# Edge tables of a graph network built inside an expert stage instead of in a stage of their own

### Which function is being tuned?

```python
edge_index = jnp.stack([src, dst])                    # dst is sorted
x = x + _L0_gnn_ref(_layernorm(x, axis=-1), edge_weight, src, dst)
x = x + _L0_ffn_ref(_layernorm(x, axis=-1)[None], ...)[0]
x = x + _L1_gnn_ref(_layernorm(x, axis=-1), edge_index, ...)
...
def _L0_ffn_ref(h, gate_w, gate_b, w1, b1, w2, b2):
    ...
    hmid = jax.nn.relu(jnp.einsum('ecd,edf->ecf', buf, w1) + b1[:, None, :])
    ybuf = jnp.einsum('ecf,efd->ecd', hmid, w2) + b2[:, None, :]
    ...
    y = jnp.nan_to_num(y, nan=0.0, posinf=10000.0, neginf=-10000.0)
def _L1_gnn_ref(x, edge_index, W, a_left, a_right):
    ...
    e_max = segment_max(e, dst, num_segments=N)
    e_exp = jnp.exp(e - e_max[dst])
    denom = segment_sum(e_exp, dst, num_segments=N)
    out = segment_sum(Wh[src] * alpha[:, :, None], dst, num_segments=N)
```

### What does the change do?

The stage `edge_tables` is dropped. A class `EdgeTables` has its steps in pieces, and `experts_by_room` calls the pieces at the beginning of chosen experts (VectorE, GpSimd) or between blocks of the up product (TensorE). A table for 7168 blocks of 14 edges takes the place of the count of all edges: one-hot matrices of the first destination of each block are summed up, and the number of blocks that begin below a node gives the block that holds the node's first edge. One indirect read per node (49 reads of 128 rows with 14 numbers) fetches that block from a copy of the destinations in DRAM, and a comparison and a sum give the place in it. The degree is the difference of neighbouring first edges. Some arrays become bf16. The loops over the experts, which had two bodies in a hardware loop and two outside, are written out eight times on all engines. The parts not shown (blanks, scans, chunk numbers) do the operations of before on the same shapes.

```diff
-def edge_tables(nc, g):
-
...
+class EdgeTables:
+
+
+    BLOCKS = NC // 2
+
+    def __init__(self, nc, g, ph, spare):
+        self.nc, self.g = nc, g
...
+    def load(self, sp):
+        g, around = self.g, self.around
+        dst, src, full = g.dst_dram, g.src_dram, NC - 1
+        e0 = full * CH
+        sp.wait_ge(self.blank, 2)
...
+        sp.dma_start(g.src_idx[LP:LP + 1, full * J:full * J + LR], dram_view(src, e0 + LP * J, [[J, 1], [1, LR]])).then_inc(self.s_in, 16)
+        sp.wait_ge(self.cast, 1)
+        sp.dma_start(g.dst_blocks.rearrange("(p c) j -> p (c j)", p=P), self.dstf[:, :]).then_inc(self.kept, 16)
+
...
+    def look_up(self, gp, tiles):
+        gp.wait_ge(self.kept, 16)
+        gp.wait_ge(self.listed, 1)
+        for t in tiles:
+            gp.indirect_dma_start(self.found[:, t, :], None, self.g.dst_blocks, bass.IndirectOffsetOnAxis(self.block_i[:, t:t + 1], 0)).then_inc(self.looked_up, 16)
+
+    def hots(self, dv, h):
+        V, n = self.nc.vector, self.BLOCKS
+        part = slice(h * n, (h + 1) * n)
+        if h:
+            dv.wait_ge(self.hot_used, h)
+        V.tensor_tensor(self.hot_lo[:, :, :], self.iota_b[:, :].unsqueeze(1).to_broadcast([P, n, P]),
+                        self.lo[:, part].unsqueeze(2).to_broadcast([P, n, P]), ALU.is_equal).then_inc(self.hot, 1)
+        V.tensor_tensor(self.hot_hi[:, :, :], self.iota_b[:, 0:NT].unsqueeze(1).to_broadcast([P, n, NT]),
+                        self.hi[:, part].unsqueeze(2).to_broadcast([P, n, NT]), ALU.is_equal).then_inc(self.hot, 1)
+
...
+    def histogram(self, dv):
+        V, ch, around = self.nc.vector, self.ch, self.around
+        dv.wait_ge(self.d_in, 5 * 16)
+        ch.do(V.tensor_copy(self.begins[:, :], around[:, :, 1]), wait=False)
+        V.tensor_copy(self.dstf[:, :].rearrange("p (c j) -> p c j", j=J), around[:, :, 1:J + 1]).then_inc(self.cast, 1)
+        dv.wait_ge(self.ops, ch.n)
+        ch.do(V.tensor_scalar(self.hi_i[:, :], self.begins[:, :], 7, None, ALU.arith_shift_right), wait=False)
+        ch.do(V.tensor_scalar(self.lo_i[:, :], self.begins[:, :], P - 1, None, ALU.bitwise_and))
+        ch.do(V.tensor_copy(self.hi[:, :], self.hi_i[:, :]), wait=False)
+        ch.do(V.tensor_copy(self.lo[:, :], self.lo_i[:, :]))
+        self.hots(dv, 0)
+        ch.do(V.tensor_tensor(self.start[:, :, :], around[:, :, 1:J + 1], around[:, :, 0:J], ALU.not_equal), wait=False)
+        ch.do(V.tensor_tensor(self.start_next[:, :, :], around[:, :, 2:J + 2], around[:, :, 1:J + 1], ALU.not_equal), wait=False)
+        self.hots(dv, 1)
+
...
+    def list_blocks(self, dv):
+        V, ch = self.nc.vector, self.ch
+        dv.wait_ge(self.numbers, 1)
+        ch.do(V.tensor_copy(self.node[:, :], self.node_i[:, :]), wait=False)
+        dv.wait_ge(self.below_done, 1)
+        ch.do(V.tensor_scalar(self.block[:, :], self.p_below, -1.0, 0.0, ALU.add, ALU.max))
...
-                def hots(c, s):
-                    dv.wait_ge(hot_free, c + 1)
-                    nc.vector.tensor_tensor(hot_lo[:, s, :, :], iota_b[:, :].unsqueeze(1).to_broadcast([P, J, P]),
-                                            lo[:, bass.ds(c, 1), :].rearrange("p a j -> p (a j)").unsqueeze(2).to_broadcast([P, J, P]), ALU.is_equal).then_inc(hot, 1)
-                    nc.vector.tensor_tensor(hot_hi[:, s, :, :], iota_b[:, 0:NT].unsqueeze(1).to_broadcast([P, J, NT]),
-                                            hi[:, bass.ds(c, 1), :].rearrange("p a j -> p (a j)").unsqueeze(2).to_broadcast([P, J, NT]), ALU.is_equal).then_inc(hot, 1)
...
+    def bounds(self, dv):
+        V, ch, g = self.nc.vector, self.ch, self.g
+        dv.wait_ge(self.looked_up, 16 * NT)
+        ch.do(V.memset(self.low[:, NT:NT + 1], float(EP)), wait=False)
+        ch.do(V.tensor_tensor(self.found, self.found, self.node[:, :].unsqueeze(2).to_broadcast([P, NT, J]), ALU.is_lt))
+        ch.do(V.tensor_reduce(out=self.rest_of[:, :], in_=self.found, axis=AX.X, op=ALU.add))
+        ch.do(V.scalar_tensor_tensor(out=self.low[:, 0:NT], in0=self.block[:, :], scalar=float(J), in1=self.rest_of[:, :], op0=ALU.mult, op1=ALU.add))
+        V.sem_inc(self.low_ready, 1)
+
...
+        dv.wait_ge(self.next_done, 1)
+        ch.do(V.tensor_tensor(g.deg[:, :], self.p_next, self.low[:, 0:NT], ALU.subtract))
+        ch.do(V.tensor_scalar(g.no_edges[:, :], g.deg[:, :], 0.0, None, ALU.is_equal))
+        ch.do(V.scalar_tensor_tensor(out=rest, in0=g.no_edges[:, :], scalar=2.0 * EP, in1=rest, op0=ALU.mult, op1=ALU.add))
+        ch.do(V.tensor_copy(g.first_edge[:, :], rest))
+
+    def count(self, pe, h):
+        mm, n = self.nc.tensor.matmul, self.BLOCKS
+        if h == 0:
+            mm(self.p_hist, self.zero_b[:, 0:NT], self.zero_b[:, :], start=True, stop=False, skip_group_check=True)
+        pe.wait_ge(self.hot, 2 * (h + 1))
+        for j in range(n):
+            last = mm(self.p_hist, self.hot_hi[:, j, :], self.hot_lo[:, j, :], start=False, stop=(h == 1 and j == n - 1), skip_group_check=True)
+        last.then_inc(self.hist_done if h else self.hot_used, 1)
+
...
+    def next_low(self, pe):
+        mm, slide = self.nc.tensor.matmul, self.g.slide
+        pe.wait_ge(self.rs_ready, 1)
+        pe.wait_ge(self.low_ready, 1)
+        mm(self.p_next, slide[:, P + 1:2 * P + 1], self.low[:, 0:NT], start=True, stop=False)
+        mm(self.p_next, slide[:, 1:P + 1], self.low[:, 1:NT + 1], start=False, stop=True).then_inc(self.next_done, 1)
...
 
-        def all_experts(eng, body):
-            body(0, 0)
-            with eng.Fori(0, E // 2 - 1) as i:
-                body(2 * i + 1, 1)
-                body(2 * i + 2, 0)
-            body(E - 1, 1)
-        final = lambda e: isinstance(e, int) and e == E - 1
-        starting = lambda e: isinstance(e, int) and e == 0
+        edges = EdgeTables(nc, g, ph, spare[:, (HB + 4) * ROOM:(NT * (D + 16))])
+        looked = (0, 0, 0, 0, 13, 25, 37, NT, NT)
+
+        def all_experts(body):
+            for e in range(E):
+                body(e, e % 2)
+        final = lambda e: e == E - 1
+        starting = lambda e: e == 0
 
         with nc.Block() as block:
...
                 rows(0)
+                edges.load(sp)
...
                         wt.load(sp, e + 1, 1 - s)
-                all_experts(sp, expert)
+                all_experts(expert)
+                edges.store(sp)
...
+                        if e == 0 and b == 3:
+                            edges.count(pe, 0)
+                        if e == 0 and b == HB - 1:
+                            edges.count(pe, 1)
+                        if e == 1 and b == 2:
+                            edges.offset(pe)
+                        if e == 1 and b == HB - 1:
+                            edges.turn(pe)
+                        if e == 4 and b == 2:
+                            edges.turn_resets(pe)
+                        if e == E - 1 and b == 4:
+                            edges.next_low(pe)
...
-                all_experts(pe, expert)
+                all_experts(expert)
...
+                edges.number(gp)
...
+                    if looked[e + 1] > looked[e]:
+                        edges.look_up(gp, range(looked[e], looked[e + 1]))
...
+                edges.blanks(dv)
...
                 def expert(e, s):
+                    if e == 0:
+                        edges.histogram(dv)
+                    if e == 1:
+                        edges.before_each(dv)
+                    if e == 2:
+                        edges.list_blocks(dv)
+                        edges.chunks(dv)
+                    if e == 3:
+                        edges.scans(dv)
+                    if e == 5:
+                        edges.reset_values(dv)
+                    if e == E - 1:
+                        edges.bounds(dv)
                     take(e, s, 0)
                     for t in range(1, RT):
                         take(e, s, t)
                         clean(e, t - 1)
                     clean(e, RT - 1)
-                all_experts(dv, expert)
+                all_experts(expert)
...
@@ -3244,7 +3334,6 @@
     constants(nc, g)
     l0_gnn(nc, g)
     l0_ffn(nc, g, a)
-    edge_tables(nc, g)
 
     gat_table(nc, g, "t1", a["L1_gnn_W"], a["L1_gnn_a_left"], a["L1_gnn_a_right"], 8, D, True, g.table, g.inject8, True)
     gather_pass(nc, g, "g1", g.table, D, 8, g.inject8)
```

More of the change, by code:

```diff
@@ new lines, with store, number, blanks @@
+class EdgeTables:
+    BLOCKS = NC // 2
+    def __init__(self, nc, g, ph, spare):
+        self.nc, self.g = nc, g
+        self.around = ph.sb("around", [P, NC, J + 2], I32)
+        self.dstf = ph.sb("dstf", [P, NC * J])
+        self.start, self.start_next, self.not_first, self.not_last, self.seen, self.seen_b, self.tmp = (
+            ph.sb(n, [P, NC, J], BF16) for n in ("start", "start_next", "not_first", "not_last", "seen", "seen_b", "edge_tmp"))
+        self.iota_b, self.zero_b = ph.sb("iota_b", [P, P], BF16), ph.sb("zero_b", [P, P], BF16)
```

(174 more changed lines are left out.)

171 lines of the change are left out of this document (removed).

### Where does the old version spend its time?

One profiled execution on the slowest core, in us unless ns is written; L12 is line 12 of the kernel. 1 busy time (PEld: TensorE's weight loads), 2 busy tenths in 40 slices (PEclk: granted clock), 3 DMA queues, 4 the chain that ended last, 5 costly groups with the idle time before them and its releaser, 6 DMA issues. The chain is left out here.

```text
span 8455.0 us, 95969 instructions
## 1 busy us (share of the span) xinstructions
PE 5326.7 (63%) x21240; PEld 4010.7 (47%) x21241; DVE 3826.2 (45%) x8776; ACT 3303.8 (39%) x7876; POOL 4630.5 (55%) x4854
## 2 busy tenths in 40 slices
PE   3269945777744555578943444556767577666796
PEld 2156634454433444456643333434545455445664
DVE  5643385777771000064440000256666566666544
ACT  0043303444424333335533333334444344444453
POOL 5021104777736777704417777677776677773143
PEclk8569956777767777769965555567777777777698
DMA  2131112444423333321121111134443344442313
GB/s 59 62 150 60 60 37 72 117 117 117 116 69 101 104 104 104 104 83 58 63 82 27 26 26 26 42 104 110 110 110 96 92 111 111 111 111 66 111 63 129
DMA packets 393415, 722.47 MB, mean 85 GB/s; under 512 B 115620, under 2 KB 250886, under 8 KB 389890
## 3 DMA queue, kind: packets, MB, share of 16 engines
q0 software_dynamic: 208976, 508.82, 22.1%
q1 hardware_dynamic: 174454, 170.25, 6.5%
q10 hardware_dynamic: 9532, 39.01, 1.1%
HBM read 600.41 MB, written 123.13 MB: 86 GB/s over the span
## 5 line engine op out<-in xcount | busy, mean ns | idle before, releaser
L717 POOL DMA_INDIRECT g_rows<-table,src_idx x2352 | 2237.8, 951 | 717.7 <-issue 717.4
L992 PE MATMUL g_p_win<-g_rows,g_hot 128*128 128x264 f32 (+1 forms) x4704 | 1523.3, 482 | 45.4 <-issue 41.6
L992 PEld LDWEIGHTS g_p_win<-g_rows,g_hot 128*128 128x128 f32 x4704 | 1083.9, 242 | 312.4 <-issue 93.0
L882 ACT ACTIVATE g_hot<-iota,near 128x128 f32<-128x128 f32 x2352 | 721.2, 386 | 445.0 <-PE g_p_win L992 392.8
L717 POOL DMA_INDIRECT g2p_rows<-rows,src_idx x784 | 751.2, 958 | 239.0 <-issue 239.0
L717 POOL DMA_INDIRECT gcnp_rows<-table,src_idx x784 | 750.1, 957 | 239.2 <-issue 239.2
L798 DVE TENSOR_TENSOR g_rows<-g_rows,g_p_w 128x1792 f32<-128x1792 f32 x336 | 679.1, 2021 | 27.0 <-ACT g_rows L910 2.7
L949 PE MATMUL g_p_turn<-slide,g_a 128*8 128x128 f32 (+1 forms) x168 | 61.0, 363 | 725.1 <-DVE g_a L757 725.1
L901 ACT ACTIVATE g_resets_f<-fwd_reset 128x112 f32 (+3 forms) x168 | 54.9, 327 | 1167.1 <-DVE g_b L769 1057.1
L805 DVE TENSOR_TENSOR agg<-agg,g2p_p_out 128x256 f32 x112 | 42.1, 417 | 960.7 <-PE g2p_p_out L954 960.7
L805 DVE TENSOR_TENSOR agg<-agg,gcnp_p_out 128x64 f32 x112 | 20.3, 221 | 975.8 <-PE gcnp_p_out L954 975.5
(11 more groups left out here) (783 smaller groups left out, 11244.1 us busy)
## 6 DMA issues: line engine op xcount, KB each, us to landing
g_rows<-table,src_idx POOLq DMA_INDIRECT x2352
c_row<-back SPq DMA_DIRECT2D x35, 896.0 KB, 7.4
back<-agg ACTq DMA_DIRECT2D x7, 1792.0 KB, 34.2
g_inj<-inject SPq DMA_DIRECT2D x56, 224.0 KB
g2p_rows<-rows,src_idx POOLq DMA_INDIRECT x784
rows<-r_row SPq DMA_DIRECT2D x98, 128.0 KB, 3.9
gcnp_rows<-table,src_idx POOLq DMA_INDIRECT x784
table<-agg SPq DMA_DIRECT2D x24, 520.0 KB, 3.0
```

The source lines that it names most:

```text
L717: gp.indirect_dma_start(rows[:, s, j, 0:width + H], None, table, bass.IndirectOffsetOnAxis(g.src_idx[:, at:at + 1], 0)).then_inc(got[s], 16)
L882: last = nc.scalar.activation(hot[:, j, :], g.iota[:, :], ACT.Square, scale=-1.0, bias=g.near[:, bass.ds(c * J + j, 1)])
L992: last = nc.tensor.matmul(p_win[:, 0:W], hot[:, j, :], rows[:, s, j, :], start=(j == 0), stop=(j == J - 1))
```

### How long did it take before?

| what | value |
| --- | --- |
| time, median of three runs | 8445.26 us |
| span of the profiled execution | 8455.0 us |
| TensorE matmul busy | 5326.7 us (63%), 21240 instructions |
| VectorE busy | 3826.2 us (45%), 8776 instructions |
| ScalarE busy | 3303.8 us (39%), 7876 instructions |
| GpSimd busy | 4630.5 us (55%), 4854 instructions |

### What did the forecast say?

The prediction took VectorE to bound the edge stage and TensorE the expert stage, in series. Its terms, -189 + 9 - 2 = -182 us, of which it kept 180, gave 8265 us, 8 times in 10 between 8248 and 8290.

### Did it help?

Change in run time: -2.1%.

The changed kernel takes 8265.92 us, the median of four runs (8263.3 to 8268.97), against 8446.16 us for the kernel before (8443.45 to 8447.33). The ratio is 0.9786 with a 95% interval from 0.9772 to 0.9800. That is 180.2 us less. The profiled execution after has a span of 8261.1 us.

The account below looks back on a forecast made before the run.

Parts of the forecast that it names:

- The removed stretch: Between the combine stage's last statistic and the next stage's first transfer: 190.4 us shrink to one handover of about 1 us, -189.
- VectorE's added work is free: Expert stage: about 11 us of one-hots and some 30 us of scans and small operations hide in about 34 us free per expert.
- GpSimd's 49 reads fit into its gaps: Expert stage: 49 reads at 1.0 us each go in packs of 12 or 13 into gaps of 46 us.
- The additions on the path: TensorE in the expert stage: about 4 us for 56 matmuls, 2 for transposes, 3 for a later start or joint wait; +9.
- The 1 to 3 us that the dropped hardware loops might give back: Expert loops: writing them out instead of using hardware loops may save 1 to 3 us, entered as -2.
- The strongest way to the other side: Expert stage: new-code waits or held-back down products, over 24 us per expert, give about 8460 us; chance of slower 0.01.
- The sum: Whole kernel: -189 + 9 - 2 = -182 us, of which 180 were kept, giving 8265 us.

### Why was the prediction right, and where its steps missed?

**The main cause** of the 180.2 us is that the stage which built the edge tables, 190.36 us in series behind the combine stage and 160.1 us of it VectorE's one-hot matrices (112.3 wide, 47.8 narrow), has shrunk to work that the expert stage hides. Two comparisons split it: with the new block search in a stage of its own the kernel took 8362.78 us, 84.7 us less than the 8447.45 us of the kernel before beside it, and the changed kernel, which has the same work inside the expert stage, 96.9 us less again. Of the 190.36 us between the combine stage and the next one 1.14 us are left.

**The removed stretch** was forecast at 189 us. The trace after has 189.22 us less between the last operation of the combine stage's statistics and the first transfer of the stage behind it. Right.

**VectorE's added work is free**, the prediction said, as each expert leaves the engine 34 us. It did 33.9 us more in the stage, where 41 were forecast: 11.0 for the one-hots as forecast, and 22.9 instead of 30 for the scans and small operations. TensorE did not wait for it. A run with 18 more rounds of one-hots, 97.4 us more of VectorE's time and none of TensorE's, took 8268.14 us, within the scatter of the changed kernel. A run with the matmuls of these rounds as well took 8324.49 us, 58.6 us more, which are 33.7 us of matmuls and 23.7 us of TensorE's waits for one buffer that was not refilled in time. So the time of this stage is TensorE's, and in these runs VectorE's work became visible only at a wait of TensorE.

**GpSimd's 49 reads fit into its gaps**, the prediction said, at 1.0 us each. One starts 1.26 us behind the other, so twelve take 15 us and not 12, and GpSimd still waited 300.9 us for VectorE. Hidden as forecast, but not without a price, as the next step shows.

**The additions on the path** were forecast at 9 us: 4 for the matmuls at full clock, 2 for transposes, 3 for a later start of the first expert or a wait at a joint. The matmuls took 3.5 us, all of TensorE's added work 5.3 us where 6 were forecast, and the expert stage became 3.87 us longer to its last scatter. The start of the first expert did not move: its first up product begins 12.0 us behind the stage's first instruction before and 12.3 us after. What was added at a joint is 4.17 us, at the end of the stage, and for a reason that the prediction did not have: GpSimd's closing drain, the `drain` instruction that it runs at the end of the stage, took 9.29 us after 113 indirect transfers instead of 5.29 us after 64. With one drain put behind the last look-ups, the closing one took 1.36 us, and from the last scatter to the combine stage's first load there were 4.70 us instead of 12.62. The prediction had counted the reads as issue time of GpSimd alone.

**The 1 to 3 us that the dropped hardware loops might give back** did not show. The kernel before with written-out loops took 8450.50 us beside 8447.45 us, ratio 1.0003 (0.9994 to 1.0013). That interval is too wide to rule out 1 us, but in the trace the expert stage, where the gain should lie, was only 0.5 us shorter.

**The strongest way to the other side** had two forms. Engines that wait for new code in each of eight bodies did not come true: the kernel before with written-out loops would have shown it, and its expert stage had 471.45 us against 471.94. Down products held back by VectorE's pieces did not come true either: in the changed kernel TensorE's waits in front of them are 4.0 us in all, for ScalarE, where 5.1 us were before.

**The sum.** Beside the removed stretch the prediction had 9 us added and 2 us given back, 7 us net, and kept 2 us less of the gain than that gave. The traces have 3.87 us in the expert stage, 4.17 us at its end and 0.48 us in the combine stage, 8.5 us net. The total of 8265 us was met to 1 us because these small misses cancel: that closeness is luck, while the removed stretch and the hiding were right by their mechanism.

### What carries over to other kernels?

Look for a stage in series that one engine fills while a neighbouring stage leaves that engine idle, and hand the work out in pieces that nobody on the bounding engine waits for; in this stage 97 us more of VectorE's time in the up phases (the up products, during which VectorE otherwise waits) cost nothing that showed, and matmuls that came before their operand was ready cost their whole wait, 23.7 us. Price what is hidden by what the bounding engine gets, here 5.3 us, and then look at both joints of the stage, since work that was hidden in the middle can come back at the barrier. Make the work smaller before hiding it: here the smaller search was worth 84.7 us and hiding it 96.9 us. What the old count would have cost there was not run. An estimate from the 0.067 us that each of 504 added matmuls took in the expert stage (33.7 us in all) puts its 784 matmuls at about 52 us of TensorE's time, where the 56 of the new search took 3.5 us.

### What did the runs show of the hardware?

The drain with which GpSimd closes a stage took longer the more indirect transfers it had issued since the drain before, although in the changed kernel the last of them landed 2.1 us after its issue and the drain began at 2.36 us. The 12.62 us from the last scatter of the expert stage to the combine stage's first load are these 2.36 us, the drain's 9.29 us, and 0.97 us to the load. The trace's records of GpSimd's sequencer give:

```
indirect transfers since the last drain          drain, us       per transfer, ns
16   (expert stage, with a drain put in earlier)  1.36            85
49   (scatter of expert rows)                     4.06            83
64   (expert stage, before)                       5.29            83
96   (rotations)                                  8.05 to 8.30    84 to 86
97   (the drain put in)                           8.0 *           82
113  (expert stage, after)                        9.29            82
210  (expert stage of two per token)              8.55            41
784  (gathers of the graph layers)                9.22 *          12
* from the end of the last issue: this drain's record opens while 8 or 12 transfers are still to be issued
```

Up to 113 it is 82 to 86 ns for each. It does not go on so: after 210 transfers it is 8.55 us, and after 784 it is 9.22 us. The size of a transfer does not show in it: after 49 reads of 128 times 56 bytes, in the kernel with the search in a stage of its own, there were 4.07 us from the last issue to the drain's end, and after 49 scatters of 128 rows of about 1 KB the drain took 4.06 us. One drain in an idle gap took the cost off the joint. The Trainium skill, page "DMA: Bandwidth & Descriptors", section "SWDGE vs HWDGE vs iDMA", says that GpSimd builds the descriptors of its own transfers in software and writes them to rings. Whether the drain waits for such work is shown by no run here.

Among the `tensor_tensor` operations that the change kept, those became faster that now have bf16 in all of their operands. These are VectorE's groups before, and then after:

```profile
L226 DVE TENSOR_TENSOR edge_seen<-edge_tmp,edge_start 128x784 f32<-128x784 f32 x1 | 1.0, 977 | 0.0
...
L217 DVE TENSOR_TENSOR edge_start<-edge_around 128x784 f32<-128x784 int32 x1 | 1.0, 975 | 5.5 <-DMA edge_around<-in_dst_dram 5.5
```

```profile
L242 DVE TENSOR_TENSOR e_start<-e_around 128x784 bf16<-128x784 int32 x1 | 1.0, 970 | 0.0
...
L283 DVE TENSOR_TENSOR e_seen<-e_edge_tmp,e_start 128x784 bf16<-128x784 bf16 x1 | 0.6, 566 | 0.0
```

The maximum of two bf16 tensors takes 566 ns instead of 977, while the comparison of int32 operands that writes bf16 stays at 970 (975 before). The Trainium skill, page "VectorE: DVE Perf Modes", section "What auto-detection actually checks", says that the mode with two elements per cycle is taken if every tensor is 16-bit with step 1 or -1; the trace agrees with that rule on both lines. The one-hots are all bf16 too, but one of their inputs repeats each element over the last axis (`to_broadcast`), which is a step of 0. They take 3892 ns for 3584 elements, 1.09 ns each, against 566 / 784 = 0.72 ns, which agrees with the part on the step.
